# Queries of the first and last block attention laid out by ScalarE instead of GpSimd

## The diff under test

A new helper, `spread_scalar`, lays out the queries of one set of eight sequences with four ScalarE copies, each scaled per partition by a column of the mask `in_four`. The first and the last block attention call it for each of the four sets, at the places shown, and GpSimd's calls of `spread` there are gone. Other parts still use GpSimd's `spread`.

```diff
+        def spread_scalar(act, name, src, u, ready):
+            act.wait_ge(sem(ready), since(ready, u // 2 + 1))
+            for h in range(4):
+                m = act.activation(MASKED[:, 8 * u:8 * u + 8, h * Q:(h + 1) * Q],
+                                   src[:, 8 * u * Q:(8 * u + 8) * Q].rearrange("p (b q) -> p b q", q=Q), ACT.Copy,
+                                   scale=cst("in_four")[:, h * Q:h * Q + 1])
+            m.then_inc(sem(name + "_masked"), 2)
...
                 act.activation(half(A4, h), ps[:, 2 + h, :], ACT.Copy, scale=SHAPE_SCALE).then_inc(sem("l0x_qc"), 1)
+                if h == 0:
+                    spread_scalar(act, "l0x", A4, 0, "l0x_qc")
+
+            def between(u):
+                if u == 1:
+                    spread_scalar(act, "l0x", A4, 3, "l0x_qc")
+                vtile(u)
+
+            spread_scalar(act, "l0x", A4, 1, "l0x_qc")
             vtile(0)
-            heads_scalar(act, "l0x", vtile)
+            spread_scalar(act, "l0x", A4, 2, "l0x_qc")
+            heads_scalar(act, "l0x", between)
...
         def l0x_gpsimd(pool):
             pool.wait_ge(sem("ld_cst"), since("ld_cst", 32))
-            spread(pool, "l0x", A4, "l0x_qc")
...
             norm_scalar(act, "hn", 0, A0, A1, "head_mean", EPS[:, 0:1], 0, lambda k: vtile(k))
+            for u in range(2):
+                spread_scalar(act, "l3a", A3, u, "l3a_qn")
             norm_scalar(act, "hn", 1, A0, A1, "head_mean", EPS[:, 0:1], 0, lambda k: vtile(2 + k))
+            for u in range(2, PAIRS):
+                spread_scalar(act, "l3a", A3, u, "l3a_qn")
...
         def l3a_gpsimd(pool):
-            spread(pool, "l3a", A3, "l3a_qn")
+            pass
```

## The program it belongs to

```python
def _L0_xattn_ref(x, context, Wq, Wk, Wv, Wo, bo):      # 16 heads of 8 features
    q, k, v = x @ Wq.T, context @ Wk.T, context @ Wv.T   # each split into heads
    scores = jnp.einsum('bhqd,bhkd->bhqk', q, k) * SCALE
    scores = jnp.where(causal[None, None, :, :], scores, -jnp.inf)
    probs = jax.nn.softmax(scores, axis=-1)
    y = jnp.einsum('bhqk,bhkd->bhqd', probs, v)          # heads joined again
    return y @ Wo.T + bo

def _L3_attn_ref(x, Wk, Wq, Wv, Wo, bo, kln_w, kln_b, qln_w, qln_b):
    k, q, v = x @ Wk, x @ Wq, x @ Wv                     # each split into heads
    k = _layernorm(k, kln_w, kln_b)                      # over the 8 features of a head
    q = _layernorm(q, qln_w, qln_b)
    ...                                                  # causal softmax attention, as above

x = x + _L0_xattn_ref(_layernorm(x, axis=-1), ctx_1024, ...)
...
x = x + _L3_attn_ref(_layernorm(x, axis=-1), ...)
x = x + _L3_ffn_ref(_layernorm(x, axis=-1), ...)
```

## Baseline

| what | before |
|---|---|
| median of three runs | 952.2 us (949.08 to 952.97) |
| the profiled execution's own time | 951.53 us |
| its span in the profile | 949.7 us |
| TensorE matmul busy | 800.6 us (84%) |
| VectorE busy | 581.7 us (61%) |
| ScalarE busy | 372.4 us (39%) |
| GpSimd busy | 207.0 us (22%) |
| granted TensorE clock, mean | 0.892 |
| granted clock in the 32nd to 34th of 40 slices (736 to 807 us) | 0.7, 0.5, 0.6 |

### Its profile

The page is one execution under the profiler, slowest core; times in us unless marked ns, Lnnn a source line. Parts: engine busy times, 40 slices in busy tenths (PEclk is TensorE's granted clock), DMA queues, the critical chain, the costliest instruction groups (busy, mean ns, idle before and its releaser), DMA issues.

```text
span 949.7 us, 24413 instructions
## 1 busy us (share of the span) xinstructions
PE 800.6 (84%) x10670; PEld 478.4 (50%) x10670; DVE 581.7 (61%) x976; ACT 372.4 (39%) x619; POOL 207.0 (22%) x253
## 2 busy tenths in 40 slices
PE   5787899998999986877672579899999767999998
PEld 2546644445866664443241346586555445444443
DVE  2866487834766775567868763576677458435342
ACT  5446365434433342362332232344334333454431
POOL 1225056541245430000050000124543040000000
PEclk9887899999999997587675689999999756999999
DMA  6020203711300005002240006230000500031000
GB/s 245 3 86 2 68 4 103 244 55 37 99 3 2 3 2 200 3 1 83 97 177 2 2 1 202 62 95 2 3 3 2 179 2 2 23 108 49 23 0 22
DMA packets 22587, 54.57 MB, mean 57 GB/s; under 512 B 4145, under 2 KB 6970, under 8 KB 22226
## 3 DMA queue, kind: packets, MB, share of 16 engines
q1 hardware_dynamic: 22482, 53.02, 16.9%
HBM read 52.39 MB, written 0.62 MB: 56 GB/s over the span
## 4 chain that ended last, share of the span: by engine, by line
PE 70%; DVE 17%; DVEq 4%; ACT 4%; issue 3%; DMA 2%; SPq 0%
PE ps L1362 7%; PE ps L2525 7%; PE ps L2508 6%; PE ps L582 3%; PE ps L1394 3%; PE ps L410 3%; PE ps L1298 3%; PE ps L1255 3%; PE ps L1082 3%; PE ps L364 3%; PE ps L1061 3%; PE ps L1067 3%; PE ps L1259 3%; PE ps L318 2%; PE ps L340 2%
## 5 line engine op out<-in xcount | busy, mean ns | idle before, releaser
L1381 ACT ACTIVATE PTXB<-ps 128x1024 f32<-128x1024 f32 x64 | 65.6, 1025 | 101.1 <-PE ps L1373 51.5
L1304 DVE TENSOR_REDUCE RX<-ps 128x4 f32<-128x1028 f32 x64 | 78.6, 1229 | 24.4 <-PE ps L1298 24.0
L1362 PE MATMUL ps<-SHARED 64*128 64x256 f32 x512 | 72.6, 400 | 3.4 <-ACT PTXB L1381 3.0
L2561 ACT ACTIVATE SHARED<-ps,BIAS 128x512 f32<-128x512 f32 x72 | 49.2, 688 | 61.5 <-PE ps L2525 51.6
L1199 POOL TENSOR_TENSOR SHARED<-SCRATCH 128x512 f32<-128x512 f32 x36 | 50.2, 1415 | 69.5 <-ACT SCRATCH L1117 69.5
L1420 POOL TENSOR_TENSOR SHARED<-SCRATCH,CST 128x1024 f32<-128x1024 f32 x16 | 31.8, 1998 | 139.5 <-DVE SCRATCH L2413 112.9
L1362 PEld LDWEIGHTS ps<-SHARED 64*128 64x128 f32 x512 | 47.3, 186 | 25.7 <-issue 20.6
L2525 PE MATMUL ps<-SHARED,TURNS 128*128 128x512 f32 x128 | 59.6, 593 | 0.5 <-ACT SHARED L2561 0.5
L2508 PE MATMUL ps<-XN,TURNS 128*128 128x512 f32 x128 | 59.7, 595 | 0.0
L376 ACT ACTIVATE SCRATCH<-SCRATCH 128x512 f32<-128x512 f32 x28 | 17.6, 630 | 93.5 <-DVE SCRATCH L386 93.5
L426 POOL TENSOR_TENSOR SHARED<-SCRATCH,CST 128x512 f32<-128x512 f32 x32 | 43.4, 1390 | 49.7 <-DVEq L2481 27.5
(11 more groups left out here) (465 smaller groups left out, 1620.2 us busy)
## 6 DMA issues: line engine op xcount, KB each, us to landing
PTXB<-in_ctx SPq DMA_DIRECT2D x32, 257.0 KB, 2.7
TURNS<-in_l2f_w SPq DMA_DIRECT2D x16, 512.0 KB, 5.5
TURNS<-in_ctx SPq DMA_DIRECT2D x8, 514.0 KB, 4.3
TURNS<-in_ctx_tok SPq DMA_DIRECT2D x8, 512.0 KB, 5.9
TURNS<-in_l3f_w SPq DMA_DIRECT2D x1, 3584.0 KB, 13.4
TURNS<-in_l0f_w SPq DMA_DIRECT2D x2, 1536.0 KB, 7.9
PX<-combine_rows SPq DMA_DIRECT2D x6, 512.0 KB, 4.1
TOK<-combine_rows SPq DMA_DIRECT2D x6, 512.0 KB, 5.0
```

What stands on the lines that cost most here:

```text
L1304: dve.tensor_reduce(NEGMAX[:, 4 * b:4 * b + 4], ps[:, 0:4, 0:KEYS], AX.X, ALU.max, negate=True).then_inc(sem(n + "_mx"), 1)
L1362: pe.matmul(ps[:, 4 + r, c * 2 * P:(c + 1) * 2 * P], KALL[64 * r:64 * r + 64, b, c * P:(c + 1) * P], QB[64 * r:64 * r + 64, b % 16, :], st ...
L1381: act.activation(PTX[:, b % 2], ps[:, 4:6, :], ACT.Exp).then_inc(sem(n + "_ex"), 1)
```

## A guess before measuring

No engine was taken as busy throughout: a chain passed between four engines sets the pace, so the first score products' start counts. 952.2 - 0.8 (first block) - 0.7 (last block) = 950.7 us, range 946.5 to 954.

## On the chip

The kernel needs nearly the same time, 0.41% less.

| what | before | after |
|---|---|---|
| median of 18 runs each | 950.68 us (946.56 to 953.42) | 946.9 us (942.15 to 950.8) |
| ratio of the runs | | 0.9959, 95% interval 0.9944 to 0.9975 |
| span of the profiled execution | 949.7 us | 945.4 us |
| GpSimd busy | 207.0 us | 187.0 us |
| ScalarE busy | 372.4 us | 384.0 us |

What follows compares the result with a forecast made beforehand.

Steps and rivals of the forecast that it cites:

- within 0.5%: Whole kernel: the case that the time changes by no more than 0.5% either way, given chance 0.79.
- First block, the first set is laid out sooner: First block: ScalarE's first set ends near 20.9 us, so score products start some 0.9 us sooner; gain about 0.8 us.
- One set costs ScalarE 1.65 us: Both blocks: a set of four ScalarE copies takes 1.65 us, as in ScalarE's own layout of the keys.
- The way to a slower end: Both blocks: at 2.4 us a set, last block some 2 us later, first 1, giving 955 us; over 0.5% slower 0.06.
- The other sets fit into ScalarE's idle time, VectorE has the pace behind: First block: later sets fall into ScalarE's idle time before the exponentials; value copies slip a little, but VectorE sets the pace.
- Last block, GpSimd slows VectorE beside it: Last block, before the key norm: beside GpSimd, scale-and-shift takes 1.53 us instead of 0.55, scaling 1.33 instead of 0.43; 1.9 us.
- ScalarE takes most of that back, 0.7 us remain: Last block: ScalarE's sets let squares start only 0.4 us sooner, not 1.9; spreading copies give about 0.5 more; gain 0.7 us.
- The clock "may move either way": Last block: TensorE's granted clock, half to six tenths, may shift either way with idle times; widens the range, not the sum.

## Looking back

### Why the prediction was right, and what it missed

The forecast was 950.7 us, 0.16% below the time of before, with a range of 946.5 to 954 us and "within 0.5%" as the likeliest case. Measured were 946.9 us and a ratio of 0.9959 (0.9944 to 0.9975): within 0.5%, in the range, but near its lower end. The measured 0.41% has two causes. The chains ahead of the first score products got 2.33 us shorter in the traces, where 1.5 were forecast; and the products behind them, which ran more of their time at the higher of TensorE's two clock levels, took 3.32 us less. The second part is the larger one, and the forecast's sum had nothing for it. Part of the hit is luck: the forecast 0.16% lies outside the measured interval of 0.25 to 0.56%, the kernel before takes 950.68 us in 18 runs, where the forecast had started from 952.2, and the time fell into the range because the forecast had widened that for a clock that could go either way.

- **First block, the first set is laid out sooner: right.** Forecast were some 0.9 us. From the first query copy to the first score product 2.44 us passed instead of 3.38, and 2.43 us in every other kernel with that layout on ScalarE.
- **One set costs ScalarE 1.65 us: right.** Two sets took 3.30 us, one 1.70. The way to a slower end (2.4 us a set) did not come about.
- **The other sets fit into ScalarE's idle time, VectorE has the pace behind: right.** From the third set's maximum to the second residual add 20.10 us passed before and after.
- **Last block, GpSimd slows VectorE beside it: right, and shown.** Two VectorE steps fell from 1.53 and 1.33 us to 0.55 and 0.43. With the whole change and GpSimd's former work put back beside it, into a buffer nobody reads, they were 1.53 and 1.33 again, and the chain to the first product went from 12.55 back to 14.19 us (13.94 before). The Trainium skill's page "SBUF — State Buffer", under "Who interferes with whom", says that VectorE and GpSimd share a pair of ports, that a VectorE instruction in a two-port mode, which a scaling or a copy can enter, is blocked for the whole of a GpSimd instruction that began before it, and that one with a single SBUF input outside those modes is not. The trace agrees: the two steps lost 0.98 and 0.90 us beside GpSimd instructions of 1.32 (eight in 10.58 us), and the two subtractions next to them, with one operand in PSUM, took 1.28 us beside GpSimd and 1.29 without it.
- **ScalarE takes most of that back, 0.7 us remain: the mechanism is right, the size half of the measured one.** The forecast let the squares start 0.4 us sooner, gave 0.5 us to the two spreading copies behind, and cut the sum to 0.7 because the last two sets would hold ScalarE until 11.4 us behind the layout's start. Measured were 0.62 us for the squares and 0.69 for the copies (0.65 and 0.88 us before, 0.43 each after), and ScalarE's last two sets ended 10.81 us behind the layout's start. So the keys' layout, which before began at 12.09, could begin at 10.68, and the chain got 1.39 us shorter. The clock has little part in that: the eight transposes on the way took 2.23 and 2.08 us, at the lower level both times. With extra products in TensorE's idle time of both kernels, at a clock of 1.00 in both, the layout on ScalarE was 0.69 us ahead (12.82 instead of 13.51); that this is the forecast's 0.7 is chance, as the extra products held up ScalarE's last two sets by some 0.3 us there.
- **The clock "may move either way": this step failed.** The forecast took the clock for a thing that widens the range and has no direction. Here it had one, and the runs show that it comes from what TensorE does in the gaps ahead of the products. In the first block the products behind the first one, up to the third set's maximum, took 11.40 us at a granted clock of 0.85 before and 10.01 us at 1.00 after; in the last block, up to the fourth set's maximum, 21.37 us at 0.55 before and 19.44 us at 0.75 after. The other traces repeat it: with GpSimd's late first set and nothing added the first block's products ran at 0.85 and 0.75, with ScalarE's early one at 1.00 in all four traces. TensorE had been idle right ahead of the first product for 1.73 and 2.56 us in the two, and for 0.76 to 1.61 in the four. With GpSimd at work beside the last block and no products added, its products took 21.35 to 21.37 us in three traces, without GpSimd 19.11 and 19.44. And the clock's part came about by itself: with a few unread products in TensorE's idle time, and the layout left on GpSimd in both blocks, the kernel of before got 0.61% faster (ratio 0.9939, 0.9911 to 0.9967), its products taking 10.03 and 18.00 us. The Trainium skill's page "TensorE: Matmul & The Clock Gate", under "What's actually happening", has a clock of two levels, 1.2 and 2.4 GHz, set by how busy TensorE has been of late; the rows agree, eight instructions taking 2.08 us at 0.50 and 1.16 us at 1.00.

In numbers, as traced: the chains give 0.94 + 1.39 = 2.33 us, against 1.5 us forecast, and the products behind them, by the clock, 1.39 us in the first block (2.68 against the kernel with the last block changed alone) and 1.93 in the last, 3.32 together, against nothing in the forecast. Where nothing was changed the two traces differ by 1.35 us the other way, which leaves 4.30, the difference of the two spans; the medians differ by 3.8. The change in the first block alone measured 0.9968 (0.9941 to 0.9995) and in the last alone 0.9976 (0.9952 to 1.0), so each block has about half, as far as these intervals tell.

What stays open: one trace was taken of each kernel, and the stretch between the first block's second residual add and the last block's layout, in which all eight kernels do the same work, took 705.3 to 712.2 us in the eight traces. Single terms of a microsecond outside the two blocks can therefore not be put down to the change, and how much of the clock's gain in the blocks is usually given back behind them was not measured. The traced execution of the kernel before with the few unread products took 952.05 us, where the median was 948.05: its two blocks are 5.2 us shorter up to the maxima, but the stretch between them is 4.0 us longer (712.19 instead of 708.18), so its gain in time rests on the runs alone. In the first block, 1.61 and 1.73 us of idle time lie close together, and why the products kept the higher clock behind the one and lost it behind the other is not shown.

### What to carry to other kernels

Where TensorE waits in a chain of small steps and a burst of products follows, price the wait twice: once for the chain, and once for the clock at which the burst will run. Read the granted clock of the burst and the idle time ahead of it; if the burst ran at the lower level behind a gap that the change shortens, the products' time belongs in the sum, with a sign. Work moved off GpSimd can also free VectorE steps that ran beside it, but not all of them: here the scaling, the scale-and-shift and the copies gained, while the subtractions with an operand in PSUM (1.28 us beside GpSimd, 1.29 without) and the reciprocals (0.55 both times) took as long as before.

### What the runs showed of the hardware that was not expected

- Twelve, four and eight unread products of 0.24 us each, set into TensorE's idle time in the last block, kept the clock at 1.00 over the 13.5 us up to the first score product and at 0.91 behind it; without them it was 0.59 and 0.55, and up to the fourth set's maximum 3.4 us more passed (21.37 against 18.00).
- An idle stretch of TensorE of 3.50 us ahead of the key norm's sums was followed by sums mostly at the higher clock (0.97 us), one of 4.20 us by sums at the lower (1.23 us). Three more traces without added products repeat the one or the other, and no limit is read from the two. Behind the shorter one the lower clock came later, and went sooner: in 2 us steps of the windows view it was below 1.00 from 764 to 784 us after, where the layout began at 759.88, and from 764 to 796 us before, where it began at 761.70.
- A product of 128x128 in float32 by an identity took 0.24 us and shows as two instructions, so that twelve of them show as 24.
